# Attention in six layers: input blocks mapped by the value-output weights first, then mixed by the probabilities with all heads added up on TensorE

**Profile.** The page is one execution under the profiler, slowest core; times in us unless marked ns, Lnnn a source line. Parts: engine busy times, 40 slices in busy tenths (PEclk is TensorE's granted clock), DMA queues, the critical chain, the costliest instruction groups (busy, mean ns, idle before and its releaser), DMA issues. The chain is left out here.

```text
span 4639.1 us, 99613 instructions
## 1 busy us (share of the span) xinstructions
PE 3802.2 (82%) x32642; PEld 2868.5 (62%) x32642; DVE 4002.4 (86%) x8839; ACT 2847.9 (61%) x5178; POOL 2317.7 (50%) x2780
## 2 busy tenths in 40 slices
PE   5775888888888888888888888888888888888886
PEld 3453666666666666666666666666666666666664
DVE  7996888888888888888888888888888888888886
ACT  4563666666666666666666666665666666666664
POOL 2332655555555554555554555555555455455452
PEclk8997999999999999999999999999999999999998
DMA  1001000000000000000000000000000000000000
GB/s 45 0 0 33 21 0 0 0 0 4 23 0 0 0 0 4 23 0 0 0 0 4 23 0 0 0 0 4 23 0 0 0 0 4 3 0 0 0 0 19
DMA packets 29050, 26.73 MB, mean 6 GB/s; under 512 B 8596, under 2 KB 26306, under 8 KB 27618
## 3 DMA queue, kind: packets, MB, share of 16 engines
q1 hardware_dynamic: 28898, 24.85, 2.1%
HBM read 22.75 MB, written 2.10 MB: 5 GB/s over the span
## 5 line engine op out<-in xcount | busy, mean ns | idle before, releaser
L1116 POOL TENSOR_TENSOR b_qk<-b_qk,b_other 128x512 f32<-128x512 f32 x768 | 967.6, 1278 | 363.6 <-DVE b_other L881 363.3
L1123 POOL TENSOR_TENSOR b_qk<-b_qk,b_inv 128x512 f32<-128x512 f32 x768 | 895.0, 1196 | 234.9 <-DVE b_inv L126 234.9
L1008 ACT ACTIVATE b_sq<-b_proj 128x512 f32<-128x512 f32 x768 | 459.1, 598 | 856.8 <-PE b_proj L1160 816.2
L1210 PE MATMUL b_mix<-b_y,b_wvo 128*128 128x128 f32 x6144 | 764.7, 283 | 77.4 <-ACT b_y L1026 77.4
L1210 PEld LDWEIGHTS b_mix<-b_y,b_wvo 128*128 128x128 f32 x6144 | 723.5, 196 | 128.8 <-ACT b_y L1026 122.7
L1101 POOL TENSOR_TENSOR b_x_lo<-b_xs,b_x_hi 128x128 fp32r<-128x128 f32 x192 | 88.5, 461 | 1376.8 <-ACT b_x_hi L1002 1376.8
L1158 PE MATMUL b_proj<-b_w_hi,b_x_hi 128*128 128x512 f32 x768 | 381.8, 497 | 322.6 <-DVE b_other L881 248.7
L1019 ACT ACTIVATE b_kT<-b_turned 64x512 f32<-64x512 f32 x768 | 453.0, 590 | 206.5 <-PE b_turned L1169 202.0
L879 DVE TENSOR_TENSOR b_qk<-b_proj,b_table 128x512 f32<-128x512 f32 x768 | 522.8, 681 | 63.7 <-ACT b_sq L1008 61.9
L881 DVE TENSOR_TENSOR b_other<-b_proj,b_table 128x512 f32<-128x512 f32 x768 | 520.8, 678 | 0.0
L884 DVE TENSOR_REDUCE b_ss<-b_sq 128x8 f32<-128x512 f32 x768 | 486.2, 673 | 0.0
(11 more groups left out here) (222 smaller groups left out, 6990.4 us busy)
## 6 DMA issues: line engine op xcount, KB each, us to landing
b_wqk<-in_Wqkv_dram SPq DMA_DIRECT2D x6, 1024.0 KB, 5.3
b_wvT<-in_WvT_dram SPq DMA_DIRECT2D x6, 512.0 KB, 7.5
b_wo<-in_Wo_dram SPq DMA_DIRECT2D x6, 512.0 KB, 9.5
a_xin<-in_xT_dram SPq DMA_DIRECT2D x1, 2048.0 KB, 8.0
a_xtok<-in_x_dram SPq DMA_DIRECT2D x8, 256.0 KB, 6.7
out_dram<-c_tok SPq DMA_DIRECT2D x8, 256.0 KB, 2.3
b_wqk<-in_W_dram SPq DMA_DIRECT2D x6, 341.0 KB, 2.9
b_qk_scale<-in_qk_scale_dram SPq DMA_DIRECT2D x6, 128.0 KB, 5.8
```

Source lines behind the costliest of these rows:

```text
L1008: act.activation(sq[:, j, :], proj[j % 2][:, :], ACT.Square).then_inc(squared.sem, 1)
L1116: pool.tensor_tensor(qk[:, i, j, :], qk[:, i, j, :], other[:, j, :], ALU.add).then_inc(rope_summed.sem, 1)
L1123: pool.tensor_tensor(x, x, inv[:, i, 8 * j:8 * j + 8].unsqueeze(2).to_broadcast([P, 8, DH]), ALU.mult).then_inc(normed.sem, 1)
L1210: mm = pe.matmul(mix[:, 0, 0:P], wvo[:, 2 * c + h, :], y[:, c, h, :], start=(h == 0 and c == 0), stop=(h == 1 and c == PAIRS - 1))
```

**Old kernel.**

| what | value |
|---|---|
| median of 3 runs | 4648.44 us (4646.15 to 4649.74) |
| the profiled execution, own time | 4640.89 us |
| its span | 4639.1 us |
| DVE busy | 4002.4 us (86%) |
| PE busy | 3802.2 us (82%) |
| PEld busy | 2868.5 us (62%) |
| ACT busy | 2847.9 us (61%) |
| POOL busy | 2317.7 us (50%) |
| mean granted TensorE clock | 0.95 |

**Reference program.**

```python
def attn_layer(x, Wqkv, qs, ksc, Wo):
    b, n, _ = x.shape
    q, k, v = split_heads(x @ Wqkv)                 # HEADS = 16, DIM_HEAD = 64
    q, k = rotary(l2norm(q) * qs), rotary(l2norm(k) * ksc)
    out = local_attention(q, k, v)                  # WINDOW = 32: softmax over 64 keys, then attn @ v
    return out.transpose(0, 2, 1, 3).reshape(b, n, INNER) @ Wo

for i in range(DEPTH):                              # DEPTH = 6
    x = attn_layer(shift_tokens(x), Wqkv[i], q_scale[i], k_scale[i], Wo[i]) + x
    x = ffn_layer(shift_tokens(x), ln_g[i], ln_b[i], W1[i], b1[i], W2[i], b2[i]) + x
```

**Modification.** The doubled tokens, their turning, the mixing of tokens by head, and the later map are gone. Instead TensorE maps each block of 32 tokens of tile t-1 by wvo (`value`): the four 32-partition parts of a PSUM bank hold four of the 16 heads each, so that four matmuls of 512 columns give all heads of the block. ScalarE copies each of the four blocks of a tile into SBUF (`place_values`). `attend` then multiplies the turned probabilities (32 columns for each window) by these values with a contraction over 4 heads x 32 keys, and adds up all heads and both blocks of keys in PSUM. The result stands by tokens, so ScalarE copies it (`att`) and TensorE turns it once. The columns of scores and probabilities are ordered by block, head and key instead of head and key; the reductions of VectorE take two axes. In ScalarE's order the copy `att`, which waits for `attended`, stands where the last two copies stood: ahead of the staging and of the exponential.

```diff
@@ ScalarE
-                        wait(act, tokens_doubled, n - 2)
                         wait(act, low_staged, n - 2)
+                        wait(act, valued, n - 3)
...
-                    def place(j):
-                        wait(act, mixed, n - 2, j)
-                        w0, h = 2 * (j // 2), j % 2
-                        act.activation(y[:, :, h, WIN * w0:WIN * w0 + 2 * WIN].rearrange("p c (w q) -> p w c q", q=WIN),
-                                       mix[:, h, :].rearrange("p (w c q) -> p w c q", w=2, q=WIN), ACT.Identity).then_inc(placed.sem, 1)
+                    def place_values(b):
+                        wait(act, valued, n - 1, b)
+                        wait(act, attended, n - 3)
+                        to = vals[:, (t - 1) % 2, b, :, :] if b < TILES - 1 else last[:, (t - 1) % TILES, :, :]
+                        act.activation(to.rearrange("p g d -> p (g d)"), val[:, :], ACT.Identity).then_inc(val_placed.sem, 1)
...
+                    if l1:
+                        place_values(0)
                     if cur:
                         square(2)
                         square(3)
...
                     if l1:
+                        place_values(1)
                         place_qk(0)
                         place_qk(1)
+                        place_values(2)
                         place_qk(2)
-                    if l2:
-                        place(0)
-                        place(1)
-                    if l1:
                         place_qk(3)
+                        place_values(3)
...
-                    if cur:
-                        wait(act, keys_turned, n)
-                        act.activation(keys[:, t, :, :].rearrange("p w d -> p (w d)"), proj[0][:, :], ACT.Identity).then_inc(keys_placed.sem, 1)
                     if l2:
-                        place(2)
-                        place(3)
+                        wait(act, attended, n - 2)
+                        wait(act, attn_projected, n - 3)
+                        act.activation(att[:, :], mix[:, 0, :], ACT.Identity).then_inc(att_placed.sem, 1)
                     if cur and t < TILES - 1:
                         stage(t + 1)
@@ VectorE (softmax)
-                            dve.tensor_reduce(half_heads(top, j), s3[j], AX.X, ALU.max).then_inc(top_found.sem, 1)
+                            dve.tensor_reduce(half_heads(top, j), by_head(s4[j]), AX.XY, ALU.max).then_inc(top_found.sem, 1)
...
-                            dve.tensor_reduce(half_heads(total, j), half_heads(prob, j), AX.X, ALU.add).then_inc(totalled.sem, 1)
+                            dve.tensor_reduce(half_heads(total, j), by_head(prob[:, j, :, :, :]), AX.XY, ALU.add).then_inc(totalled.sem, 1)
@@ GpSimd
-                    wait(pool, keys_turned, n - 2)
-                    pool.tensor_tensor(pool_pause[:, :], ident[:, 0:1], ident[:, 0:1], ALU.add)
-                    for w in range(TILES):
-                        tokens = xs[:, i, WIN * w:WIN * w + 2 * WIN].unsqueeze(1).to_broadcast([P, 2, 2 * WIN])
-                        cp = pool.tensor_copy(doubled[:, i, w, :, :], tokens)
-                    cp.then_inc(tokens_doubled.sem, 1)
@@ TensorE
-                    def mix_windows(w0):
...
+                    def value(b):
...
+                        by_quarter = wvo[:, :, :].rearrange("p (g f) d -> p f g d", f=4)
+                        for f in range(4):
+                            mm = pe.matmul(val[WIN * f:WIN * f + WIN, :].rearrange("p (g d) -> p g d", d=D),
+                                           xs[:, (t - 1) % TILES, WIN * b:WIN * b + WIN], by_quarter[:, f, :, :], start=True, stop=True)
+                        mm.then_inc(valued.sem, 1)
+
+                    def attend():
+                        wait(pe, p_placed, n - 2)
+                        wait(pe, val_placed, n - 2)
+                        wait(pe, att_placed, n - 3)
+                        wait(pe, attn_added, n - 3)
+                        for j in range(2):
+                            for b in range(2):
+                                for g in range(2):
+                                    for w in range(TILES):
+                                        at, block = ((t - 2) % TILES, w - 1 + b) if w - 1 + b >= 0 else ((t - 3) % TILES, TILES - 1)
+                                        key = vals[:, at % 2, block, 2 * j + g, :] if block < TILES - 1 else last[:, at, 2 * j + g, :]
+                                        mm = pe.matmul(mix[WIN * w:WIN * w + WIN, 0, :], probT[:, j, 2 * b + g, WIN * w:WIN * w + WIN], key, start=(j + b + g == 0), stop=(j * b * g == 1))
+                        mm.then_inc(attended.sem, 1)
...
+                    if (new or t < 3) and (prev or t >= 3):
+                        wait(pe, att_placed, n - 3)
+                        pe.transpose(mix[:, 1, :], att[:, :], ident[:, :]).then_inc(attn_projected.sem, 1)
                     if cur:
                         wait(pe, low_staged, n)
                         project(0)
                         project(1)
                     # (turn the probabilities of tile t-2)
+                    if l1:
+                        value(0)
                     if cur:
                         project(2)
                         project(3)
                     if l1:
+                        value(1)
                         turn_qk(0)
                         turn_qk(1)
...
-                    if cur:
-                        wait(pe, tokens_doubled, n)
-                        wait(pe, rotated, n, 2)
-                        for w in range(TILES):
-                            mm = pe.transpose(proj[0][:, P * w:P * w + P], doubled[:, i, w, :, :].rearrange("p r k -> p (r k)"), ident[:, :])
-                        mm.then_inc(keys_turned.sem, 1)
                     if l1:
+                        value(2)
                         turn_qk(2)
                         turn_qk(3)
-                    if l2:
...
-                        mix_windows(0)
-                    if l1:
+                        value(3)
                         score(0)
-                    if l2:
-                        mix_windows(2)
-                    if l1:
                         score(1)
                     if l2:
-                        map_heads(0)
-                        map_heads(1, range(PAIRS // 2))
+                        attend()
```

More of the change, by code:

```diff
@@ L70, in constants @@
     first = off | ((i < WIN)[:, None] & (b < WIN))
-    mask = np.stack([np.tile(np.where(m, MASKED, 0.0), (1, 8)) for m in (first, off)], 1)
+    by_block = lambda m: np.repeat(m.reshape(P, 2, 1, WIN), 8, 2).reshape(P, 512)
+    mask = np.stack([by_block(np.where(m, MASKED, 0.0)) for m in (first, off)], 1)
     out = dict(ident=ident, late=late, block=block.reshape(P, 4 * K), spread=spread, rep16=rep16,
@@ L675, in attention_layers @@
         turned = [ctx.enter_context(nc.psum_tensor(f"b_turned{i}", [P, 4, P], F32)) for i in range(2)]
-        mix = ctx.enter_context(nc.psum_tensor("b_mix", [P, 2, 512], F32))
+        val = ctx.enter_context(nc.psum_tensor("b_val", [P, 512], F32))
+        mix = ctx.enter_context(nc.psum_tensor("b_mix", [P, 2, D], F32))
         wqk = sb("wqk", [P, 2 * INNER])
@@ L690, in attention_layers @@
         ident16 = sb("ident16", [P, P], BF16)
-        xs = sb("xs", [P, 2, WIN + P])
-        doubled = sb("doubled", [P, 2, TILES, 2, 2 * WIN])
+        xs = sb("xs", [P, TILES, P])
         x_hi, x_lo = sb("x_hi", [P, 2, P], F32R), sb("x_lo", [P, 2, P], F32R)
-        keys = sb("keys", [P, TILES, TILES, D])
+        vals = sb("vals", [P, 2, TILES - 1, 4, D])
+        last = sb("last", [P, TILES, 4, D])
         sq = sb("sq", [P, 4, 512])
@@ L699, in attention_layers @@
         top, total = sb("top", [P, HEADS]), sb("total", [P, HEADS])
-        prob, probT = sb("prob", [P, HEADS, 2 * WIN]), sb("probT", [P, PAIRS, P])
-        y = sb("y", [P, PAIRS, 2, P])
+        prob, probT = sb("prob", [P, 2, 2, 8, WIN]), sb("probT", [P, 2, 4, P])
+        att = sb("att", [P, D])
         xn_hi, xn_lo = sb("xn_hi", [P, L], F32R), sb("xn_lo", [P, L], F32R)
@@ L733, in attention_layers @@
         p_turned, p_placed = event("p_turned", 2), event("p_placed", 2)
-        keys_turned, keys_placed = event("keys_turned"), event("keys_placed")
-        mixed, placed = event("mixed", 4), event("placed", 4)
+        valued, val_placed = event("valued", 4), event("val_placed", 4)
+        attended, att_placed = event("attended"), event("att_placed")
         attn_projected, attn_added = event("attn_projected"), event("attn_added")
@@ L818, in _ @@
                 dve.memset(x[:, 2 * HID:].bitcast(F32), 0.0)
+            dve.memset(last[:, TILES - 1, :, :], 0.0)
             dve.memset(vectors[:, :, :], 0.0).then_inc(fixed_made.sem, 1)
@@ L863, in body @@
                         x = at_slot(slice(0, P), s if t >= 3 else before)[:, at:at + P]
-                        dve.tensor_tensor(x, x, mix[:, 0, 0:P], ALU.add).then_inc(attn_added.sem, 1)
```

(84 more changed lines are left out.)

10 lines of the change are left out of this document (4 added, 6 removed).

**Forecast.** VectorE was taken to set the pace, newly waiting for ScalarE's late exponential. Onto the kernel before, 144 steps of 1.5 us add 216 us and earlier matmuls give back some 25: 4840 us, range 4730 to 4950.

**Outcome.** The kernel now needs 6.6% more time.

The changed kernel takes 4954.26 us (median of 4 runs, 4946.19 to 4954.56) beside 4648.02 us of the kernel before: a ratio of 1.0661, 95% interval 1.0648 to 1.0673. That is 306 us slower, in the direction that was forecast and just beyond the forecast range.

A forecast was written before the change was run, and what follows sets the result against it.

The forecast's parts named there:

- last term: Whole kernel: 144 steps of 1.5 us make 216 us; slightly earlier scores and feed-forward matmuls give back some 25.
- VectorE sets the pace: Steady stretch: VectorE busy 695.11 of 800 us, TensorE 674.63; TensorE's map runs during the softmax and delays nobody.
- The four 32-column parts overlap: TensorE's new matmuls: if they overlap like the scores, `attend` takes about 2 us, each value block about 1 us.
- The scores end about where they did: TensorE's scores: value blocks fall into idle time or replace the mixing, so the scores' end hardly moves.
- The exponential comes 1.5 us late: ScalarE: staging and exponential stand behind `att` and `attend`; VectorE's sum waits 1.5 us in 144 steps, 216 us.
- 0.2 us ahead of need: ScalarE in the old step: exponential at 2010.09, read as that much earlier than VectorE needed it.
- Earlier scores and feed-forward matmuls give back 25 us: TensorE's scores and feed-forward matmuls: slightly earlier, they take some 25 us off the 216 us.
- The strongest way to the other side: Without the mixing's copies, scores end over 1.5 us earlier, hiding `attend`: 4600 us; chance of faster 0.14.

**Why the time rose, and where the prediction missed.**

The changed kernel took 306 us more, and the main cause is one wait in ScalarE's order. The copy of the mixed values waits for TensorE's last matmuls of the step, and staging and exponential stand behind it. With that copy moved behind the exponential and all else of the change kept, the kernel took 4617.46 us instead of 4954.26 us, 26 us less than the kernel before in the same comparison. With such a wait put into the kernel before, and nothing else, it took 4935.74 us instead of 4642.95 us. So the change of arithmetic is not what costs.

The step of the prediction that failed is its last term. It priced the wait only as a late exponential, 216 us, put the late staging of the next tile, which stands behind the same wait, at nothing, and counted 25 us back. Measured, the late exponential was 184 us, and the rest of the step cost 129 us more instead of giving 25 back.

Point by point:

- VectorE sets the pace: right. Its busy time is 4005.4 us against 4002.4 us, and all of the loss is idle time of VectorE.
- The four 32-column parts overlap, so that `attend` (the mixing by the probabilities) takes about 2 us and a value block about 1 us: right. `attend` took 1.9 us and a value block (eight matmul instructions) 1.06 us at full clock. The Trainium skill, "TensorEngine Tiling (Array Packing)", Key Properties, says that tiles operate independently; the trace agrees, with 144 ns of busy time for each 512-column value matmul that lasts 649 ns.
- The scores end about where they did: right in the sum, since the wait of VectorE for them is 183.5 us against 171.8 us. In step 1 the first maximum came 0.83 us later behind the rotation, for the reason given below.
- The exponential comes 1.5 us late in 144 steps, 216 us: right in place and nearly in size. VectorE's wait for it grew by 1.42, 1.46 and 0.95 us in steps 0, 1 and 2: 3.83 us by 48 sequences are 184 us. The prediction also read the old exponential as 0.2 us ahead of need; the row says that VectorE's sum waited 0.20 us for it, so it was already behind. The 1.5 us don't rest on that reading. The Trainium skill, "TensorE: Matmul & The Clock Gate", Architectural detail, calls ScalarE strictly first in, first out; the trace agrees, since the exponential's input was there about 1.6 us before it ran, behind the copy and the staging.
- Earlier scores and feed-forward matmuls give back 25 us, and nothing else is lost: this is the step that failed. Instead, the rest cost 129 us: 1.39 us in step 0, 1.24 us in step 1 and 0.34 us in step 3 of each sequence, less 0.27 us in step 2. The prediction saw that the staging comes late, but asked only what the exponential behind it costs. The staged tokens feed TensorE's projections of the next tile: their wait for the tokens rose from 42.2 to 208.4 us, and fell to 34.5 us with the copy moved.
- In step 1 this is followed by a slow clock, which the prediction left out. In the step that was looked at, TensorE idles 1.32 us ahead of the projections and twice 0.8 us behind them, its granted clock falls to 0.50 (1.2 GHz), and the first value block (1.61 us instead of 1.07) and most of the second pair of projections then run slowly ahead of the second half of the rotation, for which VectorE waits. With the copy moved, the granted clock of step 1 is 1.00 and this part is gone. With the copy left in place and useless matmuls put into the gaps, step 1 took 18.99 us instead of 20.23 (medians) at an unchanged wait for the exponential, so the clock is shown to be most of this part. The Trainium skill, "TensorE: Matmul & The Clock Gate", HAM oscillation, describes waits for DMA between groups of matmuls, after which the next group runs slowly. The rows show such a slow group behind shorter gaps, which waits for other engines made. The low clock alone does not make the loss: the kernel before with only the added wait fell to a clock of 0.909 too, but has no value block ahead of the rotation, and apart from the exponential it lost just 16 us.
- Step 0 lost 1.32 us ahead of the rotation, 63 us in all, and keeps this loss when the copy is moved (10.02 us against 8.60), so it is not the wait's. There TensorE idles 3.7 us for the normalised tokens of the feed-forward layer (177.1 us by 48), where it was 2.2 us (105.5 by 48), and the feed-forward matmuls behind that run longer at the slow clock: those of the second group take 0.63 us in the mean, where they took 0.41. That the low clock makes this loss is argued from these rows. Where useless matmuls filled the gap, the same matmuls ran at 0.40 to 0.42 us, but those kernels met a new gap of 2.5 us right behind, so the price was not isolated.
- The strongest way to the other side was that the scores end early enough to hide `attend`, at 4600 us. That did not happen. But 4617.46 us is what the change takes once staging and exponential don't stand behind `attend`. That this is 26 us below the kernel before, and the forecast gave 25 us back, is luck: the feed-forward step got 0.54 us longer and step 0 1.08 us, where the forecast had earlier feed-forward matmuls as a gain.

Where the gain of the change is, with the copy moved: step 2 takes 19.56 us instead of 21.52. About half of that (3.22 us instead of 4.29 for maxima and subtraction) goes with nothing standing any more between the copies of k on ScalarE, which is read from the order and not tested; and the exponential is ready in time in all of steps 0 to 2. Step 2 gives 1.96 us per sequence and step 1 0.21 us, less 1.08 us in step 0 and 0.54 us in step 3: 0.55 us by 48 sequences, 26 us.

**What to carry to other kernels.**

When a change moves work between engines, look at what stands behind each new wait in the waiting engine's order, not only at the busy times: a copy of 0.28 us that waited for the right matmuls at the wrong place cost about 300 us. Price everything that stands behind it, the staging of the next tile as well as the exponential. Such a test is cheap both ways, by moving the one instruction in the new kernel and by putting the one wait into the old kernel. Idle time of TensorE is not free room: matmuls put ahead of the step that sets the pace are to be priced at the clock that the gaps around them leave. And a higher granted clock is not a gain by itself, as 0.952 came with 4984.56 us and 0.941 with 4617.46 us.

**What was not expected of the hardware.**

- Five matmuls without use in each of steps 1 to 3 and twelve more in step 3 brought up an idle time of TensorE of 2.1 to 2.9 us at nearly each jump back of its loop: 95.1 us in 40 gaps against 12.2 us in four without them. VectorE waited 97.5 us for the matmul behind it, where it was 23.8. At the same time the DMA queue of the instructions moved 6.98 MB instead of 1.52 MB, with a 16 KB packet at the start of each gap. That the longer loop has its instructions fetched anew at the jump is read from these numbers and was not tested.
- One added wait of ScalarE, with no matmul added, removed or changed, took the mean granted clock of TensorE from 0.95 to 0.909.
- Two-axis reductions over 32-element runs cost the same as one-axis reductions over 64: 688 and 680 ns for a reduction of 128x512 elements, as before.
